# A graph network on one core: seven count passes in place of eight, and a re-cut first layer

## The chip, the core and the metric

The kernel runs on one core of a Trainium2 chip. Its time is the device time of one execution in microseconds (us). The core's engines are TensorE (PE; its weight loads are listed apart, as PEld), VectorE (DVE), ScalarE (ACT), GpSimd (POOL) and SyncE (SP), each with its own program in order; they meet at semaphores. PE writes its results to the eight banks of PSUM; everything else lies in SBUF.

## What is computed

There are 6250 nodes with 256 features, 100000 edges sorted by their target node, and 500 edge types. The layers, cut to what matters here:

```python
# layer 0
m     = clifford_linear(h[src] * rel[type], msg_w, msg_b)      # one message an edge
m     = m * sigmoid(rel[type] @ gate_w + gate_b) * (deg_src[src] * deg_dst[dst]) ** -0.5
h_agg = segment_sum(m, dst)
x     = layernorm(x + clifford_linear(h + h_agg, upd_w, upd_b))
# layers 1, 2, 3: the same edges, no types
mean  = segment_sum(h[src], dst) / max(deg, 1)
h     = relu(mean @ Wl.T + bl + h @ Wr.T)                       # no relu in layer 3
out   = layernorm(x + h3)
```

## The kernel before

**Chunks and quads.** A chunk is 128 edges, a quad four chunks (`GC`): 782 chunks, 196 quads (`NG`). Since the edges are sorted, a quad touches a narrow range of targets.

**Layer 0** runs one slot of a written-out loop per quad (plus 11 slots behind the last). POOL gathers the four chunks' source rows and one chunk's relation rows with five indirect DMAs (L1485, L1491) into a ring of four quads; it waits for `s_free`, which VectorE raises when a quad's rows are used up (L1761). For the other three chunks PE makes the relation rows from type one-hots (L1992) that ScalarE and VectorE build (L1599, L1613, L1771); chunk 1's go to bank 0, chunk 2's to bank 1, chunk 3's to bank 7. VectorE multiplies relation rows by source rows (`message`, L1757), one instruction a chunk, and builds the target one-hots (L1738); PE sums the messages by target (`sums`, L2008). Each third quad closes a window, which is turned and added into the aggregate.

**Counts.** The same loop prepares layers 1 to 3. For the targets from node `D0` on it makes a dense matrix of edge counts (source by target, bf16): for each chunk behind `C0`, VectorE makes two one-hots (`count_hots`: L1795, 128 wide, and L1796, 832 wide), PE multiplies them (L2041), ScalarE copies the product out of PSUM (`stage_count`, L1656) and VectorE adds it into a ring (`count_add`, L1815). Pieces of the ring are stored to HBM and cleared for reuse (L1806), 64 columns at a time. `counts_at` spreads the chunks over two positions of each slot: all but the last of a quad's in the first, the last in the second.

**Blocks.** A block is 128 nodes, 49 in all. In layer 0 a block starts at the earliest each third slot: `product` (PE, L2104), then on VectorE `degrees` (L1852 to L1854) and `take` (L1870: the message bias times the sum of the edge weights, plus PE's sum; L1873: times the degree factor, plus the node), then `turn` and `update` on PE, `give`, `moments` and `normalise` on VectorE.

**Layers 1 to 3** sum the neighbours in two ways. Targets below `D0` go the sparse way: POOL gathers rows (four indirect DMAs a quad, L1485, ring of four), ScalarE and VectorE split them into two parts (`row_highs` L1622, `row_lows` L1827; the latter frees the ring's place through `s_row_lo`), PE sums by one-hots (`sums`, L2015, eight matmuls a quad). Targets from `D0` on go the dense way, in `PASSES` passes of 512 target columns (the last 256): for each pass and each block of source nodes, a unit of four matmuls (`dense_unit`, L2055) of the split node rows (L1632, L1835) with the widened counts (L1635). `unit_slot` spreads the units evenly over the slots of the sparse quads, up to ten slots before the last (`EARLY`). A block's `product` and `take` (L2104, L2077, L1884) come in the slot after its last window or pass; in layer 3 a block starts at the earliest ten slots after the fifth before it.

The order of the work on each engine is fixed by these loops; each engine runs its list in order.

Of the kernel before, what the change touches and what calls it, by code (L numbers as in the profile page):

```python
# [44 lines left out]
P = 128  # L45
# [7 lines left out]
COUNT_HOTS = 3  # L53
SEG_RING = 1024
ACT_HOTS = 3
POOL_REL = ((0,),)
PASSES, PASS_COLS, LAST_COLS = 8, 512, 256
# [21 lines left out]
def gnn_program(nc, x, src, dst, typ, rel, msg_w, msg_b, upd_w, upd_b, gate_w, gate_b,  # L79
# [68 lines left out]
    with ExitStack() as ctx:  # L148
# [3 lines left out]
        def sb(name, shape, dt=F32, scope=None):  # L152
            return (scope or ctx).enter_context(nc.sbuf_tensor(name, shape, dt))

        bank = [ctx.enter_context(nc.psum_tensor(f"bank{i}", [P, 512], F32)) for i in range(8)]
# [16 lines left out]
                 "staged": STAGES * KEYS // 2, "lo_hot": COUNT_HOTS * P // 2, "key_hot": COUNT_HOTS * KEYS // 2}  # L172
# [1058 lines left out]
        def one_round_layer(k):  # L1231
# [125 lines left out]
            with ExitStack() as tmp:  # L1357
# [20 lines left out]
                if first:  # L1378
# [15 lines left out]
                    lo_hot = lent_seg("lo_hot").bitcast(BF16).rearrange("p (r w) -> p r w", r=COUNT_HOTS)  # L1394
# [82 lines left out]
                with nc.Block() as block:  # L1477
# [234 lines left out]
                    def _(dve):  # L1712
# [31 lines left out]
                        def message(g, c):  # L1744
                            if c >= chunks_of(g):
                                return
                            if c == 0:
                                dve.wait_ge(s_rows[g % ring], rows_full(g))
                                if g >= MSGS:
                                    dve.wait_ge(s_seg, g - MSGS + 1)  # L1750
                            if c in pool_rel(g):
                                relation = rel_rows[:, g % ring, pool_rel(g).index(c), 0:D + 1]
                            else:
                                r = products(g) + c - len(pool_rel(g))
                                dve.wait_ge(s_rel_mm, r + 1)
                                relation = relation_bank[r % 3][:, 0:D + 1]
                            dve.tensor_tensor(msg[:, g % MSGS, c, 0:D + 1], relation,  # L1757
                                              rows[:, g % ring, c, 0:D + 1], ALU.mult).then_inc(s_msg, 1)
                            if c == chunks_of(g) - 1:
                                dve.wait_ge(s_msg, GC * g + c + 1)  # L1760
                                dve.sem_inc(s_free, 1)  # L1761
# [27 lines left out]

                        def count_hots(i):  # L1790
# [4 lines left out]
                            dve.tensor_scalar(lo_hot[:, slot, :], iota_b[:, :], src_lo[:, i:i + 1], None, ALU.is_equal)  # L1795
# [117 lines left out]
                        if first:  # L1913
                            for i in counts_at(0) + counts_at(1):
                                count_hots(i)
# [282 lines left out]
```

## Time and profile before

| | |
|---|---|
| median of three runs | 3449.13 us (3446.71 to 3449.34) |
| the profiled execution | 3449.99 us, of which the trace spans 3447.5 |
| busy share of the span | PE 87%, PEld 74%, DVE 72%, ACT 68%, POOL 62% |
| granted TensorE clock, mean | 0.941 |
| DMA | 575.72 MB, 167 GB/s |

Busy is the share of the span in which an engine had an instruction running; instructions of one engine overlap a little, so the pitch from start to start can be shorter than the duration. An idle time is put down to what ended it ("releaser"); "issue" is a time that waits for nothing the profile shows, a name such as DVEq the sequencer of that engine.

### The profile page before, as it was taken

To read this page: it belongs to the slowest core of one execution; us is meant where nothing else is said; L and a number is where in the kernel's file an instruction comes from. 1 tells how busy PE (TensorE), PEld (TensorE's weight loads), DVE (VectorE), ACT (ScalarE), POOL (GpSimd) and SP (SyncE) were. 2 spreads that over 40 slices of the span, in tenths; PEclk is the share of its full clock that TensorE was granted. 3 is DMA by queue.
4 is the path that set the end of the run, shared out by engine and by line. 5 is a ranking of instruction groups with operands and counts; after the bars stand their busy time and mean duration, and the time that the engine had idled before them with its cause. 6 is when DMAs were issued, how large, how long until landed. Compare 5 with 4: busy or idle time off the path is not lost. (4 is left out here: it accounts for less than half of the span.)

```text
span 3447.5 us, 55957 instructions
## 1 busy us (share of the span) xinstructions
PE 2986.8 (87%) x17027; PEld 2548.7 (74%) x17027; DVE 2496.2 (72%) x5700; ACT 2340.1 (68%) x4157; POOL 2138.9 (62%) x1993
## 2 busy tenths in 40 slices
PE   5558888888888889888699999889999969999985
PEld 4457777777777777777488888768888857888774
DVE  7868888888888888888566565746665656666676
ACT  1057777777777777777388787668877838777761
POOL 6267777777777777777265555656555556555551
PEclk6579999999999999999799999989999989999997
DMA  4255656555555555656476665476565547666542
GB/s 133 79 133 158 159 158 162 151 152 164 152 159 158 160 155 156 166 152 164 147 246 186 189 185 178 139 248 200 176 190 187 167 143 250 190 197 196 180 141 76
DMA packets 345442, 575.72 MB, mean 167 GB/s; under 512 B 44709, under 2 KB 242678, under 8 KB 345142
## 3 DMA queue, kind: packets, MB, share of 16 engines
q1 hardware_dynamic: 249753, 316.82, 29.8%
q0 software_dynamic: 91872, 252.80, 26.3%
q8 instruction: 143, 2.34, 0.3%
q10 hardware_dynamic: 3517, 2.48, 0.3%
q14 instruction: 157, 1.29, 0.1%
HBM read 487.13 MB, written 84.78 MB: 166 GB/s over the span
## 5 line engine op out<-in xcount | busy, mean ns | idle before, releaser
L1485 POOL DMA_INDIRECT rows_arena<-table_h,src_idx x936 | 996.5, 1065 | 736.1 <-DVE row_pairs L1827 391.8
L2055 PE MATMUL bank<-wide_counts,h_pairs 128*128 128x512 f32 (+1 forms) x4704 | 1061.3, 382 | 66.3 <-ACT wide_counts L1635 46.5
L1485 POOL DMA_INDIRECT rows_arena<-table_scaled_x,src_idx x782 | 870.7, 1113 | 376.4 <-issue 252.9
L2055 PEld LDWEIGHTS bank<-wide_counts,h_pairs 128*128 128x128 f32 x4704 | 844.4, 191 | 226.8 <-issue 71.2
L1992 PE MATMUL bank<-rel_pairs,ftype_hot 125*128 125x258 f32 x4688 | 726.8, 303 | 50.6 <-ACT ftype_hot L1613 50.6
L1835 DVE TENSOR_TENSOR h_pairs<-rows_arena,h_pairs 128x512 fp32r<-128x512 f32 x600 | 400.0, 682 | 411.2 <-ACT h_pairs L1632 408.9
L1992 PEld LDWEIGHTS bank<-rel_pairs,ftype_hot 125*128 125x128 f32 x4688 | 636.1, 195 | 83.1 <-ACT ftype_hot L1613 50.7
L1635 ACT CAST wide_counts<-rows_arena 128x1024 fp32r<-128x1024 bf16 (+1 forms) x600 | 635.1, 1058 | 21.0 <-DMA rows_arena<-edge_counts 20.5
L1656 ACT CAST rows_arena<-bank 128x448 bf16<-128x448 f32 (+1 forms) x940 | 427.4, 507 | 219.1 <-DVE fcount L1815 127.4
L1632 ACT CAST h_pairs<-rows_arena 128x512 fp32r<-128x512 f32 x600 | 367.7, 613 | 293.3 <-PE bank L2055 246.6
L1613 ACT ACTIVATE ftype_hot<-rows_arena,ones 125x384 fp32r<-125x384 f16 x588 | 318.6, 607 | 133.9 <-PE bank L1992 133.2
L2041 PE MATMUL bank<-rows_arena 128*128 128x448 bf16 (+1 forms) x940 | 250.8, 349 | 175.9 <-ACT rows_arena L1656 135.3
L1827 DVE TENSOR_TENSOR row_pairs<-rows_arena,row_pairs 128x1024 fp32r<-128x1024 f32 x234 | 282.4, 1208 | 141.1 <-ACT row_pairs L1622 136.4
L2008 PE MATMUL bank<-rows_arena 128*128 128x258 f32 x1564 | 375.1, 382 | 0.0
L1815 DVE TENSOR_TENSOR fcount<-fcount,rows_arena 128x832 bf16 x470 | 276.3, 588 | 129.1 <-issue 48.7
L1599 ACT ACTIVATE rows_arena<-rows_arena,type_neg 125x384 f16<-125x384 int32 x588 | 320.3, 618 | 46.8 <-DMA rows_arena<-in_edge_type_dram 46.6
L2015 PE MATMUL bank<-row_pairs,rel_pairs 128*128 128x256 f32 x1872 | 288.5, 298 | 54.3 <-DVE row_pairs L1827 54.1
L2008 PEld LDWEIGHTS bank<-rows_arena 128*128 128x128 f32 x1564 | 294.2, 192 | 51.8 <-issue 0.9
L2015 PEld LDWEIGHTS bank<-row_pairs,rel_pairs 128*128 128x128 f32 x1872 | 247.9, 195 | 70.0 <-issue 66.6
L1622 ACT CAST row_pairs<-rows_arena 128x1024 fp32r<-128x1024 f32 x234 | 245.0, 1048 | 79.6 <-DMA rows_arena<-table_h,src_idx 60.0
L1757 DVE TENSOR_TENSOR rows_arena<-bank,rows_arena 128x257 f32<-128x257 f32 x586 | 227.0, 413 | 22.7 <-PE bank L1992 22.2
L2104 PE MATMUL bank<-wT_msg,arena 128*128 128x256 f32 x784 | 217.4, 401 | 23.7 <-DVEq L1899 11.8
(186 smaller groups left out, 3103.2 us busy)
## 6 DMA issues: line engine op xcount, KB each, us to landing
rows_arena<-edge_counts SPq DMA_DIRECT2D x273, 512.0 KB, 3.8
edge_counts<-fcount SPq DMA_DIRECT2D x60, 832.0 KB, 7.3
rows_arena<-in_edge_type_dram SPq DMA_DIRECT2D x195, 187.5 KB
rows_arena<-table_h SPq DMA_DIRECT2D x36, 512.0 KB, 7.2
rows_arena<-table_h,src_idx POOLq DMA_INDIRECT x936, 3.5
rows_arena<-table_scaled_x,src_idx POOLq DMA_INDIRECT x782
table_h<-chunk_info SPq DMA_DIRECT2D x96, 128.0 KB, 4.0
rows_arena<-edge_counts SPq DMA_DIRECT2D x39, 256.0 KB, 3.0
```

What stands on the lines that cost most here:

```text
L1485: pool.indirect_dma_start(out=rows[:, g % ring, c, :], out_offset=None, in_=table[:, :], in_offset=bass.IndirectOffsetOnAxis(ap=src_idx[:, ...
L1599: last = act.activation(type_off[:, kk, 0:n], types_i[:, g % TYPES, 0:n], ACT.Abs, bias=type_neg[:, kk:kk + 1])
L1613: last = act.activation(type_hot[:, g % 2, kk, 0:n], type_off[:, kk, 0:n], ACT.Relu, bias=ones[0:RP, 0:1], scale=-1.0)
L1632: act.copy(h_pairs[:, v % HALVES, 0, 0:n, :], h_res[:, b:b + n, :]).then_inc(s_half_hi, 1)
L1635: act.copy(wide_counts[:, v % HALVES, 0:n, 0:cols], count_tile[:, t % ATILES, 0:cols, b % HTILE:b % HTILE + n].rearrange("p c b -> p b c") ...
L1656: last = act.copy(staged[:, i % STAGES, lo:hi, :].rearrange("p t w -> p (t w)"), bank[2 + h][:, 0:(hi - lo) * KEY_W])
L1827: dve.tensor_tensor(row_pairs[:, g % ROW_PAIRS, 1, :, :], rows[:, g % ring, :, :], row_pairs[:, g % ROW_PAIRS, 0, :, :].bitcast(F32), ALU. ...
L1835: dve.tensor_tensor(h_pairs[:, v % HALVES, 1, 0:n, :], h_res[:, b:b + n, :], h_pairs[:, v % HALVES, 0, 0:n, :].bitcast(F32), ALU.subtract) ...
L1992: last = pe.matmul(relation_bank[r % 3][:, 0:RW], type_hot[:, g % 2, kk, i * P:(i + 1) * P], rel_pairs[:, kk, part, :], start=(kk == 0 and ...
L2008: last = pe.matmul(seg_bank[w % 2][:, 0:sum_cols], hot[:, g % HOTS, c, :], msg[:, g % MSGS, c, 0:sum_cols], start=(g % GW == 0 and c == 0) ...
L2015: last = pe.matmul(seg_bank[w % 2][:, 0:sum_cols], hot[:, g % HOTS, c, :], row_pairs[:, g % ROW_PAIRS, part, c, :], start=(g % GW == 0 and ...
L2055: last = pe.matmul(bank[2 + h][:, 0:cols_of(w)], h_pairs[:, v % HALVES, part, b % HALF, h * P:(h + 1) * P], wide_counts[:, v % HALVES, b % ...
```

## The change

- `PASSES` goes from 8 to 7. From the code: `D0` moves from node 2410 to 2922, the sparse quads of layers 1 to 3 from 78 to 94, the dense units of a layer from 392 to 343, the counted chunks from 470 to 406, the 64-column stores from 60 to 52.
- `counts_at` now deals the counted chunks evenly over the two positions. Before, 78 quads counted three chunks (two in the first position); now 14 do, the rest two.
- Banks 0 and 1 become one tensor, so that one VectorE product makes the messages of chunks 1 and 2 (`paired_message`). Its place in the slot is behind `count_add`.
- One VectorE comparison makes the 128-wide one-hots of a whole quad (`lo_hots`) from a ring of two quads.
- The copy of the weight sum (L1852) and the bias step of `take` (L1870) go; PE adds the bias into `product`'s sum by a matmul with one row of contraction.

```diff
-PASSES, PASS_COLS, LAST_COLS = 8, 512, 256
+PASSES, PASS_COLS, LAST_COLS = 7, 512, 256
...
-        bank = [ctx.enter_context(nc.psum_tensor(f"bank{i}", [P, 512], F32)) for i in range(8)]
+        bank01 = ctx.enter_context(nc.psum_tensor("bank01", [P, 2, 512], F32))
+        bank = [bank01[:, 0, :], bank01[:, 1, :]]
...
-                quad = [i for i in range(ND if first else 0) if i * NG // ND == position // 2]
-                return quad[-1:] if position % 2 else quad[:-1]
+                return [i for i in range(ND if first else 0) if i * 2 * NG // ND == position]
...
+                        def paired_message(g):
+                            n = min(2, chunks_of(g) - 1)
+                            if n > 0:
+                                dve.wait_ge(s_rel_mm, products(g) + n)
+                                dve.tensor_tensor(msg[:, g % MSGS, 1:1 + n, 0:D + 1], bank01[:, 0:n, 0:D + 1],
+                                                  rows[:, g % ring, 1:1 + n, 0:D + 1], ALU.mult).then_inc(s_msg, n)
...
+                        def lo_hots(g):
...
+                                if of_older:
+                                    dve.wait_ge(s_count, of_older[-1] + 1)
+                                dve.tensor_tensor(lo_hot[:, g % 2, 0:n, :],
+                                                  iota_b[:, :].unsqueeze(1).to_broadcast([P, n, P]),
+                                                  src_lo[:, i:i + n].unsqueeze(2).to_broadcast([P, n, P]), ALU.is_equal)
...
-                            dve.tensor_scalar(lo_hot[:, slot, :], iota_b[:, :], src_lo[:, i:i + 1], None, ALU.is_equal)
...
-                            dve.tensor_copy(s_sum[:, b:b + 1], pick_bank[:, 0:1])
...
-                                step(dve.scalar_tensor_tensor(out=vec[:, b % 2, :], in0=bias["msg"][:, :],
-                                                              scalar=s_sum[:, b:b + 1], in1=ps,
-                                                              op0=ALU.mult, op1=ALU.add))
-                                dve.scalar_tensor_tensor(out=vec[:, b % 2, :], in0=vec[:, b % 2, :],
+                                dve.scalar_tensor_tensor(out=vec[:, b % 2, :], in0=ps,
...
                                 if s < NG:
-                                    message(s, 0)
+                                    gathered_message(s)
                                 for b in at(s, 1):
                                     degrees(b)
-                                if s < NG:
-                                    message(s, 1)
                                 for i in counts_at(2 * s - 2):
                                     count_add(i)
+                                if s < NG:
+                                    paired_message(s)
                                 for b in at(s, 3):
                                     give(b)
+                                lo_hots(s + 1)
                                 for i in counts_at(2 * s + 2):
                                     count_hots(i)
                                 if s < NG:
-                                    message(s, 2)
-                                if s < NG:
-                                    message(s, 3)
+                                    last_message(s)
                                     window_hots(s)
...
+                            if first:
+                                for at in parts:
+                                    last = pe.matmul(sum_bank(j)[:, 0:D], seg_ring[0:1, at:at + P], bias["msg"][0:1, :],
+                                                     start=False, stop=(at == parts[-1]))
```

## Rows read from the trace of the kernel before

**Rows 1.** Busy time by stretch: layer 0's quads, layer 1, layer 3's end

```profile
core 0: us, PE busy (x) PEld busy (x) DVE busy (x) ACT busy (x) POOL busy (x), PEclk, DMA share, GB/s
175.00:1641.00 1466.00, 1255.96 (x7822) 1078.53 (x7823) 1228.23 (x3396) 1058.42 (x2289) 1068.41 (x977) 0.97 0.58 156
...
1698.00:2263.00 565.00, 528.91 (x2734) 451.81 (x2734) 341.88 (x549) 421.80 (x602) 336.28 (x314) 0.96 0.61 188
...
3377.00:3447.50 70.50, 40.11 (x170) 31.53 (x170) 45.74 (x141) 9.76 (x36) 0.00 (x0) 0.84 0.20 65
```

**Rows 2.** Waits, whole span: engine and line, waited for, total, times, longest

```profile
POOL rows_arena L1485 <- DVE row_pairs L1827: 391.8, 142, 6.8
...
POOL rows_arena L1485 <- DVEq L1761: 123.5, 78, 8.6
...
DVE fcount L1815 <- DVE fcount L1806: 38.8, 46, 0.8
...
DVE rows_arena L1757 <- PE bank L1992: 22.2, 17, 5.8
```

**Rows 3.** Lines by form: shapes, count, busy us, mean ns, idle before

```profile
L1485 POOL DMA_INDIRECT rows_arena<-table_h,src_idx x936 | 996.5, 1065 | 736.1 <-DVE row_pairs L1827 391.8 <-issue 241.2 <-POOLq L697 103.1
...
L2055 PE MATMUL bank<-wide_counts,h_pairs 128*128 128x512 f32 x4116 | 983.7, 395 | 60.8 <-ACT wide_counts L1635 46.5 <-DVEq L1848 13.5
...
L1485 POOL DMA_INDIRECT rows_arena<-table_scaled_x,src_idx x782 | 870.7, 1113 | 376.4 <-issue 252.9 <-DVEq L1761 123.5
...
L2015 PE MATMUL bank<-row_pairs,rel_pairs 128*128 128x256 f32 x1872 | 288.5, 298 | 54.3 <-DVE row_pairs L1827 54.1
...
L2104 PE MATMUL bank<-wT_msg,arena 128*128 128x256 f32 x784 | 217.4, 401 | 23.7 <-DVEq L1899 11.8 <-DVEq L1888 10.8 <-DVE arena L1785 0.9
...
L1491 POOL DMA_INDIRECT rows_arena<-table_relations,type_idx x196 | 199.6, 1018 | 59.7 <-issue 59.7
...
L1738 DVE TENSOR_TENSOR rows_arena<-iota_w,dst_local 128x512 f32<-128x512 f32 x196 | 135.8, 693 | 29.8 <-DVE rows_arena L1757 2.0
...
L604 DVE TENSOR_TENSOR lo_hot<-iota_rep,idx_h 128x1024 bf16<-128x1024 bf16 x97 | 73.1, 754 | 8.8 <-PE bank L659 8.7
...
L1806 DVE TENSOR_SCALAR fcount<-fcount 128x3328 bf16<-128x3328 bf16 x56 | 61.3, 1094 | 0.0
...
L1870 DVE SCALAR_TENSOR_TENSOR rows_arena<-bias_msg,s_sum,bank 128x256 f32<-128x256 f32 x49 | 23.3, 476 | 2.0 <-ACT ddst L1688 1.8
```

**Rows 4.** Timeline in layer 0: start, duration (us), what, idle before

```profile
902.38 0.59 DVE L1815 TENSOR_TENSOR fcount<-fcount,rows_arena 128x832 bf16 x1 [0.98 <-DVE fcount L1815]
...
903.91 0.25 DVE L1795 TENSOR_SCALAR rows_arena<-iota_b,chunk_info 128x128 bf16<-128x128 bf16 x1
904.08 0.43 DVE L1796 TENSOR_SCALAR rows_arena<-iota_key,chunk_info 128x832 bf16<-128x832 f16 x1
...
904.43 0.75 DVE L1757 TENSOR_TENSOR rows_arena<-bank,rows_arena 128x257 f32<-128x257 f32 x2
...
905.36 0.53 PE L2041 MATMUL bank<-rows_arena 128*128 128x448 bf16 x2
...
906.27 0.60 DVE L1815 TENSOR_TENSOR fcount<-fcount,rows_arena 128x832 bf16 x1
...
906.78 0.25 DVE L1795 TENSOR_SCALAR rows_arena<-iota_b,chunk_info 128x128 bf16<-128x128 bf16 x1
```

**Rows 5.** Timeline of POOL: the first and the last gather of layers 1 and 3

```profile
1698.37 0.94 POOL L1485 DMA_INDIRECT rows_arena<-table_h,src_idx  x1 [55.14 <-POOLq L697]
...
2236.44 0.94 POOL L1485 DMA_INDIRECT rows_arena<-table_h,src_idx  x1 [0.30 <-issue]
...
2824.33 0.94 POOL L1485 DMA_INDIRECT rows_arena<-table_h,src_idx  x1 [24.19 <-POOLq L697]
...
3374.79 0.95 POOL L1485 DMA_INDIRECT rows_arena<-table_h,src_idx  x1 [0.30 <-issue]
```

**Rows 6.** Timeline of VectorE: first and last of layer 3's 17 takes behind its gathers

```profile
3380.09 0.48 DVE L1884 SCALAR_TENSOR_TENSOR chunk_info<-bank,rdeg,chunk_info 128x256 f32<-128x256 f32 x1
...
3437.22 0.48 DVE L1884 SCALAR_TENSOR_TENSOR chunk_info<-bank,rdeg,chunk_info 128x256 f32<-128x256 f32 x1 [0.85 <-DMA chunk_info<-table_h]
```

More of the change, by code:

```diff
@@ L53 @@
 COUNT_HOTS = 3
+QUAD_COUNTS = 3
 SEG_RING = 1024
@@ L153, in sb @@
             return (scope or ctx).enter_context(nc.sbuf_tensor(name, shape, dt))
-        bank = [ctx.enter_context(nc.psum_tensor(f"bank{i}", [P, 512], F32)) for i in range(8)]
+        bank01 = ctx.enter_context(nc.psum_tensor("bank01", [P, 2, 512], F32))
+        bank = [bank01[:, 0, :], bank01[:, 1, :]]
+        bank += [ctx.enter_context(nc.psum_tensor(f"bank{i}", [P, 512], F32)) for i in range(2, 8)]
         arena_w = {"raw": 3 * EB * P, "rawf": 3 * EB * P, "w_raw": 6 * DH * D, "blades": 8 * C, "rel_sb": RK * D,
@@ L1302, in counts_at, with lo_place @@
             def counts_at(position):
-                quad = [i for i in range(ND if first else 0) if i * NG // ND == position // 2]
-                return quad[-1:] if position % 2 else quad[:-1]
+                return [i for i in range(ND if first else 0) if i * 2 * NG // ND == position]
+            def lo_place(i):
+                g = next(g for g in range(NG) if i in counts_at(2 * g) + counts_at(2 * g + 1))
+                return g % 2, i - (counts_at(2 * g) + counts_at(2 * g + 1))[0]
             halves = ((0, HT0), (HT0, TPW))
@@ L1742, in window_hots @@
                                               ALU.is_equal).then_inc(s_hot_d, 1)
[L1744 to L1761, printed above, removed]
@@ new lines, in rows_landed, with give_rows_back, gathered_message @@
+                        def rows_landed(g):
+                            dve.wait_ge(s_rows[g % ring], rows_full(g))
+                            if g >= MSGS:
+                                dve.wait_ge(s_seg, g - MSGS + 1)
+                        def give_rows_back(g):
+                            dve.wait_ge(s_msg, GC * g + chunks_of(g))
+                            dve.sem_inc(s_free, 1)
+                        def gathered_message(g):
+                            rows_landed(g)
+                            dve.tensor_tensor(msg[:, g % MSGS, 0, 0:D + 1], rel_rows[:, g % ring, 0, 0:D + 1],
+                                              rows[:, g % ring, 0, 0:D + 1], ALU.mult).then_inc(s_msg, 1)
+                            if chunks_of(g) == 1:
+                                give_rows_back(g)
@@ new lines, in paired_message @@
+                        def paired_message(g):
[4 more added lines that the diff above has]
+                                                  rows[:, g % ring, 1:1 + n, 0:D + 1], ALU.mult).then_inc(s_msg, n)
+                                if chunks_of(g) == 1 + n:
+                                    give_rows_back(g)
@@ L1763, in type_last, with last_message @@
+                        def last_message(g):
+                            if chunks_of(g) == GC:
+                                dve.wait_ge(s_rel_mm, products(g) + GC - 1)
+                                dve.tensor_tensor(msg[:, g % MSGS, GC - 1, 0:D + 1], bank[7][:, 0:D + 1],
+                                                  rows[:, g % ring, GC - 1, 0:D + 1], ALU.mult).then_inc(s_msg, 1)
+                                give_rows_back(g)
                         def type_last(g):
@@ L1913, in _ @@
                         if first:
+                            lo_hots(0)
                             for i in counts_at(0) + counts_at(1):
@@ L2040, in count_product @@
                             for h, (lo, hi) in enumerate(halves):
-                                last = pe.matmul(bank[2 + h][:, 0:(hi - lo) * KEY_W], lo_hot[:, i % COUNT_HOTS, :],
+                                quad_slot, place = lo_place(i)
+                                last = pe.matmul(bank[2 + h][:, 0:(hi - lo) * KEY_W], lo_hot[:, quad_slot, place, :],
                                                  key_hot[:, i % COUNT_HOTS, lo * KEY_W:hi * KEY_W], start=True, stop=True)
@@ L2104, in product @@
                                 last = pe.matmul(sum_bank(j)[:, 0:D], agg[:, h, b * P:(b + 1) * P],
-                                                 w_l[:, h, :], start=(h == 0), stop=(h == DH - 1))
+                                                 w_l[:, h, :], start=(h == 0), stop=(h == DH - 1 and not first))
+                            if first:
+                                for at in parts:
+                                    last = pe.matmul(sum_bank(j)[:, 0:D], seg_ring[0:1, at:at + P], bias["msg"][0:1, :],
+                                                     start=False, stop=(at == parts[-1]))
                             last.then_inc(s_a, 1)
```

8 lines of the change are left out of this document (6 added, 2 removed).

## The prediction

> **What bounds the kernel now.** I read the busy time by stretch first, then the waits of each stretch, then the durations by form, and last the timeline of a few slots.
>
> Layer 0's quads take 1466 us, 7.48 us each. VectorE is busy for 1228 of them, TensorE for 1256, and POOL's 978 gathers for 1068 [rows 1]. No engine looks full. The waits decide. VectorE's idle time is mostly its own: the add behind a clear waits for the clear (38.8 us), the second of two adds in a row waits 0.98 us for the first, while for TensorE's relation rows the messages wait only 22.2 us in 196 quads [rows 2, 4]. So VectorE's list, with its own pauses, sets the pace. POOL waits for it: 123.5 us on the returned rows (`s_free`) [rows 2]. POOL is close behind: 1070.3 us of gathers over 978 is 1.094 us, and 0.30 us of issue stands ahead of each [rows 3, 5], so 978 x 1.394 = 1364 us. That is the floor of layer 0 as long as a gather keeps its length: 102 us below today. TensorE's floor is its 1256.
>
> In layer 1 TensorE is busy for 529 of 565 us [rows 1]; it sets the pace until the dense units are done. POOL gathers from 1698.4 to 2237.4, 539 us, but its 312 gathers need only 312 x (1.065 + 0.30) = 426 [rows 3, 5]; in the three layers it waits 391.8 us for `row_lows` to give rows back [rows 2]. Layer 2 repeats this. In layer 3 the gathers span 551 us, and behind the last one follow 17 takes from 3380.1 to 3437.2, 3.57 us apart [rows 5, 6]: the end of the kernel is a queue of blocks, with TensorE at 40 of 70 us [rows 1].
>
> **Layer 0, VectorE.** A counted chunk costs, from start to start, 0.17 us (L1795), 0.35 (L1796) and 0.51 (L1815) [rows 4]: 64 fewer are 64 x 1.03 = 66 us. Sixty-four quads no longer have two adds in one position; the pause of 0.98 us between them [rows 4] is worth 0 to 63 us, as not every pair shows it; I take 20. Eight clears go: 8 x (1.094 + 38.8/46) = 15 us [rows 2, 3]. Two messages of 257 elements take 0.75 us back to back, one VectorE product of 512 takes 0.69 [rows 3, 4]: 196 x 0.06 = 12 us, or 27 if the two did not overlap (0.41 each); I take 15. The bias step goes: 49 x 0.476 = 23 us [rows 3]; the tiny copy I count at nothing. The narrow one-hots come out even. Removed are 406 x 0.17 = 69 us. A two-tensor product of 257 elements has a pitch near 0.35 us by the pair above, and a quad's comparison is 256 wide: 196 x 0.35 = 69. The bounds are 0.25 us (the row it replaces, a gain of 20) and 0.50 (a loss of 29). Sum: 66 + 20 + 15 + 15 + 23 = 139 us, from 1466 to 1327.
>
> The removed comparison does 128 elements in 0.25 us and the wide one 832 in 0.43, so the marginal element is far cheaper than in the two-tensor form, 512 in 0.69 [rows 3, 4]. The Trainium skill says why (VectorE: DVE Perf Modes, the perf-mode tier table): a one-tensor compare on 16-bit data can run four elements a cycle, a two-tensor operation two at most, and one with float32 operands one. By that the merged comparison wins only the fixed cost of an instruction; the rows agree, and the sum would not change.
>
> **Layer 0, the others.** TensorE loses 64 count products of 0.53 us (34 us) [rows 4] and gains 56 bias products (49 blocks, seven of them in two parts). The trace has no matmul with one row of contraction over 256 columns; the nearest are `product`'s, 217.4/784 = 0.28 us [rows 3], two entries for each float32 matmul: at most 56 x 0.55 = 31 us, at least nothing. I take 31: TensorE stays at 1253. They lie behind the two matmuls of `product`, ahead of the signal for `degrees`, which comes a slot later. POOL stays at 1364. The new waits: the paired message needs two relation products where its first half needed one, and stands behind `count_add`; behind it in line are `give`, both kinds of one-hots and the last message, and TensorE's next product for bank 0 waits for it. TensorE makes chunk 1's and 2's rows early in its slot and has chunk 3's, a count product and `sums` to do meanwhile, so I count this at nothing; without that cover it is one relation product a quad, about a third of a microsecond after what the count saves. `lo_hots` waits for counts two quads old, already done.
>
> So VectorE could go down 139 us, but POOL allows 102. With 1327, 1364 and 1253 within a tenth of each other and a block only every third or fourth slot, some of that is lost in unevenness: I take 90.
>
> **Layers 1 and 2.** The dense pass removes 196 matmuls of 983.7/4116 = 0.239 us, 47 us; the 16 added quads bring 128 of 288.5/1872 = 0.154 us, 20 us [rows 3]. TensorE: 27 us less. POOL: 16 x 4 x 1.365 = 87 us more, 513 in all where the stretch is 539: 26 us less at best. Both limits now coincide. Units come evenly and blocks in bursts of four to six, so neither will be reached: I take 14 for each layer, with 0 and 26 as bounds.
>
> **Layer 3.** The stretch of the gathers could fall from 551 to 513 by POOL. TensorE gains the 27, but by the schedule 35 blocks instead of 29 start before the dense work ends: 6 x about 2.5 us (nine `product`-like entries of 0.28 [rows 3]) = 15, so 12 remain. Then the queue: 9 blocks start past the last quad's slot, not 16; 7 x 3.57 = 25 us [rows 6]. Of 37 I take 33.
>
> **Sum.** 90 + 14 + 14 + 33 = 151 us. The profiled execution took 3450.0 (span 3447.5 and 2.5 around it), the median is 0.9 lower: 3450 - 151 = 3299, so 3298 us for the median.
>
> **Rivals.**
> - *Gathers stop being layer 0's floor.* Their mean of 1.094 us lies above the 0.94 of an undisturbed one [rows 3, 5], and VectorE's count work, which thins by a seventh, may be what stretches them. Then layer 0 gains the full 139, the later layers their 26 + 26 + 37: 3450 - 228 = 3222. Against it: the later layers' 1.065, without any counts, is hardly better [rows 3]. Chance 0.16. The Trainium skill speaks for it (SBUF — State Buffer, who interferes with whom): VectorE in a two-port mode, or with two SBUF inputs, shuts out POOL's own accesses, and the narrow comparison leaves the first group but joins the second.
> - *Near-ties cost more.* With three engines within a tenth, layer 0 gains half (45) and the later layers only the shorter queue (25): 3380. For it: TensorE's fullness today rests on POOL waiting 391.8 us [rows 2], which is to vanish. Chance 0.14.
> - *The pair holds TensorE up.* If its later place costs every quad the third of a microsecond above, 196 x 0.33 = 65 of the 90 are lost; with 61 from the later layers: 3364. The 22.2 us of waits [rows 2] speak against it. Chance 0.11.
> - *Slower: the added gathers don't fit.* If the 48 added quads stand on the path, 3 x 87 = 262 us, against 90 + 25: 3450 + 147 = 3597. It decides from the point where more than 115 of the 262 us find no room in POOL's waits, that is, where less than 147 of the 391.8 can be filled. Those waits are 142 single ones [rows 2], spread over the slots, so I give it 0.05.
> - Nothing moves: 0.02.
>
> **Numbers.** The forecast has 0.52, with a range of its own from 3260 to 3340. Down to 3215 most of the first rival is in, up to 3378 the third and half of the second; some 2 in 10 stay outside. A change below 0.2% (7 us) can't be told from none. Only the slower rival lies above: faster 0.93, same 0.02, slower 0.05.
>
> **What would show it.** Layer 0's quads in about 1376 us; the waits on `s_free` down from 123.5 to some 30 or less while gathers keep 1.09 us; the merged comparison near 0.4 us; the bias entries at most 0.28 us; in later layers waits for `row_lows` below 150 us in all, the gathers' stretch near 525 in layers 1 and 2; some ten takes behind the last gather. Wrong would be: messages that wait for TensorE in most quads (the pair), gathers far from 1.09 or 1.07 us, or a TensorE with idle time in every slot of the dense part.

## The result and the profile after

The changed kernel takes 3276.57 us (median of 8, 3268.13 to 3282.86) where the kernel before takes 3449.24 (8, 3443.65 to 3452.65): a ratio of 0.9501, 95% interval 0.9487 to 0.9515. That is 172.7 us less; the forecast was 151 less, and its range 3260 to 3340 us. The profiled execution took 3279.36 us, with a span of 3274.7.

The stretches of layer 0, layer 1 and the end, the answer to [rows 1]. Columns: window, its length, busy us and instructions of PE, PEld, DVE, ACT, POOL, the granted clock, DMA share, GB/s.

```profile
174.00:1539.00 1365.00, 1255.19 (x7832) 1076.79 (x7833) 1128.44 (x2715) 1005.16 (x2170) 1041.01 (x978) 0.97 0.60 163
1593.00:2123.00 530.00, 493.84 (x2625) 422.90 (x2626) 349.93 (x542) 397.87 (x563) 412.38 (x376) 0.96 0.65 201
3227.00:3274.70 47.70, 23.67 (x106) 19.06 (x105) 28.57 (x87) 6.87 (x24) 0.00 (x0) 0.82 0.20 66
```

In layer 0 TensorE has as much to do as before, VectorE 100 us less, in 101 us less time. In layer 1 POOL does 376 gathers in less time than 312 took.

The waits of the whole span, to [rows 2]. Columns: engine and line, what it waited for, total us, times, longest.

```profile
DVE fcount L1851 <- issue: 55.6, 81, 2.0
...
PE bank L2024 <- DVE rows_arena L1775: 35.3, 29, 3.2
...
POOL rows_arena L1492 <- DVEq L1760: 31.5, 21, 8.5
...
DVE fcount L1851 <- DVE fcount L1842: 30.4, 36, 0.9
...
DVE rows_arena L1775 <- PE bank L2024: 23.0, 18, 9.4
```

POOL's wait for returned rows in layer 0 (L1760) fell from 123.5 to 31.5 us. One wait is new: TensorE's relation rows (L2024) wait 35.3 us for the paired message (L1775) to empty banks 0 and 1. The paired message waits 23.0 us for them in turn, as the messages before waited 22.2.

The costs by form, to [rows 3]. Columns: shapes, count, busy us, mean ns, then the idle time before them and what ended it.

```profile
L1492 POOL DMA_INDIRECT rows_arena<-table_h,src_idx x1128 | 1236.0, 1096 | 451.7 <-issue 361.1 <-POOLq L700 80.9 <-DVE row_pairs L1863 9.6
...
L1492 POOL DMA_INDIRECT rows_arena<-table_scaled_x,src_idx x782 | 841.3, 1076 | 301.7 <-issue 270.2 <-DVEq L1760 31.5
...
L1498 POOL DMA_INDIRECT rows_arena<-table_relations,type_idx x196 | 199.7, 1019 | 59.7 <-issue 59.7
...
L1775 DVE TENSOR_TENSOR rows_arena<-bank,rows_arena 128x514 f32<-128x514 f32 x195 | 133.7, 686 | 25.1 <-PE bank L2024 23.0 <-DVE fcount L1857 1.6
...
L1823 DVE TENSOR_TENSOR rows_arena<-iota_b,chunk_info 128x256 bf16<-128x256 bf16 x182 | 75.8, 417 | 1.5
...
L1842 DVE TENSOR_SCALAR fcount<-fcount 128x3328 bf16<-128x3328 bf16 x48 | 51.9, 1082 | 0.0
...
L2141 PE MATMUL bank<-bias_msg,rows_arena 1*128 1x256 f32 x112 | 39.3, 442 | 0.0
```

In the later layers the gathers' wait for `row_lows` is gone (391.8 to 9.6 us), while each gather became longer (1065 to 1096 ns). In layer 0 a gather became shorter (1113 to 1076 ns for the node rows).

First and last gather of layer 0, layer 1 and layer 3 in POOL's timeline, to [rows 5]. Columns: start, duration, what, idle before and its releaser.

```profile
174.93 1.19 POOL L1492 DMA_INDIRECT rows_arena<-table_scaled_x,src_idx  x1 [38.65 <-issue]
...
1537.55 1.20 POOL L1498 DMA_INDIRECT rows_arena<-table_relations,type_idx  x1 [0.30 <-issue]
...
1593.34 0.94 POOL L1492 DMA_INDIRECT rows_arena<-table_h,src_idx  x1 [54.60 <-POOLq L700]
...
2121.77 0.95 POOL L1492 DMA_INDIRECT rows_arena<-table_h,src_idx  x1 [0.30 <-issue]
...
2696.47 0.94 POOL L1492 DMA_INDIRECT rows_arena<-table_h,src_idx  x1 [26.33 <-POOLq L700]
...
3225.45 0.95 POOL L1492 DMA_INDIRECT rows_arena<-table_h,src_idx  x1 [0.30 <-issue]
```

First and last of the ten takes behind the last gather in VectorE's timeline, to [rows 6]:

```profile
3231.05 0.48 DVE L1916 SCALAR_TENSOR_TENSOR chunk_info<-bank,rdeg,chunk_info 128x256 f32<-128x256 f32 x1
...
3263.05 0.48 DVE L1916 SCALAR_TENSOR_TENSOR chunk_info<-bank,rdeg,chunk_info 128x256 f32<-128x256 f32 x1
```

From such rows, where the time went (first start to end of the last gather; the mean gather of a stretch is the sum of its durations by their count):

| part | before, us | after, us | difference | mean gather, before and after | forecast |
|---|---|---|---|---|---|
| layer 0 | 1467.7 | 1363.8 | -103.9 | 1.094, 1.064 | -90 |
| layer 1 | 539.0 | 529.4 | -9.6 | 1.073, 1.097 | -14 |
| layer 2 | 539.0 | 523.6 | -15.4 | 1.073, 1.085 | -14 |
| layer 3 | 551.4 | 529.9 | -21.5 | 1.048, 1.106 | -8 |
| behind the last gather | 71.8 | 48.3 | -23.5 | | -25 |
| start and gaps | | | +1.2 | | 0 |

### The profile page after: what moved, and what is told of

Read it like the earlier page. It is cut to its first block and busy times, and to the rows that moved or that the text cites. A ratio compares the mean times of both kernels' runs of the same rounds, so it can differ in the third digit from the quotient of the medians.

```text
span 3274.7 us, 54693 instructions
## 1 busy us (share of the span) xinstructions
PE 2909.4 (89%) x16843; PEld 2485.1 (76%) x16843; DVE 2434.5 (74%) x5026; ACT 2223.9 (68%) x3945; POOL 2348.3 (72%) x2185
## 5 line engine op out<-in xcount | busy, mean ns | idle before, releaser
L1492 POOL DMA_INDIRECT rows_arena<-table_h,src_idx x1128 | 1236.0, 1096 | 451.7 <-issue 361.1
L1492 POOL DMA_INDIRECT rows_arena<-table_scaled_x,src_idx x782 | 841.3, 1076 | 301.7 <-issue 270.2
L2088 PE MATMUL bank<-wide_counts,h_pairs 128*128 128x512 f32 (+1 forms) x4116 | 941.9, 382 | 74.1 <-ACT wide_counts L1642 47.8
L2088 PEld LDWEIGHTS bank<-wide_counts,h_pairs 128*128 128x128 f32 x4116 | 731.5, 192 | 213.0 <-issue 79.1
L2024 PE MATMUL bank<-rel_pairs,ftype_hot 125*128 125x258 f32 x4688 | 714.3, 300 | 86.6 <-ACT ftype_hot L1620 50.9
L2024 PEld LDWEIGHTS bank<-rel_pairs,ftype_hot 125*128 125x128 f32 x4688 | 625.6, 194 | 141.8 <-issue 61.6
L1642 ACT CAST wide_counts<-rows_arena 128x1024 fp32r<-128x1024 bf16 (+1 forms) x525 | 549.7, 1047 | 17.7 <-DMA rows_arena<-edge_counts 17.5
L1863 DVE TENSOR_TENSOR row_pairs<-rows_arena,row_pairs 128x1024 fp32r<-128x1024 f32 x282 | 343.2, 1217 | 222.4 <-ACT row_pairs L1629 216.5
L1871 DVE TENSOR_TENSOR h_pairs<-rows_arena,h_pairs 128x512 fp32r<-128x512 f32 (+1 forms) x525 | 352.4, 683 | 207.6 <-ACT h_pairs L1639 204.2
L1663 ACT CAST rows_arena<-bank 128x448 bf16<-128x448 f32 (+1 forms) x812 | 367.8, 505 | 146.4 <-PE bank L2074 121.0
L1639 ACT CAST h_pairs<-rows_arena 128x512 fp32r<-128x512 f32 (+1 forms) x525 | 320.8, 611 | 193.6 <-PE bank L2088 148.6
L2047 PE MATMUL bank<-row_pairs,rel_pairs 128*128 128x256 f32 x2256 | 346.5, 298 | 64.9 <-DVE row_pairs L1863 64.2
L1851 DVE TENSOR_TENSOR fcount<-fcount,rows_arena 128x832 bf16 x406 | 238.0, 586 | 117.1 <-issue 55.6
L2074 PE MATMUL bank<-rows_arena 128*128 128x448 bf16 (+1 forms) x812 | 217.6, 350 | 42.7 <-ACT rows_arena L1663 29.7
L1498 POOL DMA_INDIRECT rows_arena<-table_relations,type_idx x196 | 199.7, 1019 | 59.7 <-issue 59.7
```

The costliest lines, as they stand in the source:

```text
L1492: pool.indirect_dma_start(out=rows[:, g % ring, c, :], out_offset=None, in_=table[:, :], in_offset=bass.IndirectOffsetOnAxis(ap=src_idx[:, ...
L1639: act.copy(h_pairs[:, v % HALVES, 0, 0:n, :], h_res[:, b:b + n, :]).then_inc(s_half_hi, 1)
L1642: act.copy(wide_counts[:, v % HALVES, 0:n, 0:cols], count_tile[:, t % ATILES, 0:cols, b % HTILE:b % HTILE + n].rearrange("p c b -> p b c") ...
L1663: last = act.copy(staged[:, i % STAGES, lo:hi, :].rearrange("p t w -> p (t w)"), bank[2 + h][:, 0:(hi - lo) * KEY_W])
L1863: dve.tensor_tensor(row_pairs[:, g % ROW_PAIRS, 1, :, :], rows[:, g % ring, :, :], row_pairs[:, g % ROW_PAIRS, 0, :, :].bitcast(F32), ALU. ...
L1871: dve.tensor_tensor(h_pairs[:, v % HALVES, 1, 0:n, :], h_res[:, b:b + n, :], h_pairs[:, v % HALVES, 0, 0:n, :].bitcast(F32), ALU.subtract) ...
```

## The experiments

The question was whether the terms of the sum are real, above all the 38 us counted for the re-cut of layer 0, and what sets the pace now.

**The passes alone.** The kernel before with one constant changed.

```diff
-PASSES, PASS_COLS, LAST_COLS = 8, 512, 256
+PASSES, PASS_COLS, LAST_COLS = 7, 512, 256
```

> The kernel before with seven passes and nothing else of the change. If POOL's gathers are the floor (theory), layer 0 loses the 66 + 20 + 15 us of VectorE's list that go with the counts and then meets the gathers: its stretch of gathers falls from 1468 to 1375-1400 us, the later layers do what they do in the changed kernel (72 us less in all), and the time is about 3300 us. If the re-cut of layer 0 is what lets it reach the floor (rival), layer 0 stays above 1420 and the time is 3330 or more.

3257.68 us, ratio 0.9443 (0.9427 to 0.9458). This is faster than the whole change by 19 us, and the intervals of the two ratios do not touch; both expectations were missed, as both had it at 3300 us or more. Layer 0's gathers span 1351.2 us, 12.6 less than in the changed kernel, and the gap to layer 1 is 47.0 instead of 54.6; the later layers (522.1, 530.7, 530.6) and the tail (49.5) are alike. Layer 0 by its window, and by the form of the later gathers:

```profile
173.00:1525.00 1352.00, 1222.23 (x7756) 1058.41 (x7757) 1155.27 (x3219) 1010.58 (x2182) 1045.05 (x978) 0.98 0.60 166
```
```profile
L1485 POOL DMA_INDIRECT rows_arena<-table_h,src_idx x1128 | 1237.4, 1097 | 445.3 <-issue 365.4 <-POOLq L697 73.1 <-DVE row_pairs L1827 6.8
```

VectorE is busy for 27 us longer than in the changed kernel and still done earlier; TensorE has 33 us less.

**The re-cut alone.** The changed kernel with eight passes and the counts dealt as before.

```diff
-PASSES, PASS_COLS, LAST_COLS = 7, 512, 256
+PASSES, PASS_COLS, LAST_COLS = 8, 512, 256
...
-                return [i for i in range(ND if first else 0) if i * 2 * NG // ND == position]
+                quad = [i for i in range(ND if first else 0) if i * NG // ND == position // 2]
+                return quad[-1:] if position % 2 else quad[:-1]
```

> The re-cut layer 0 (paired message, one narrow comparison a quad, bias on TensorE) with eight passes and the old dealing of the counts. Theory: VectorE's list is 15 + 23 us shorter, the later layers don't move: 3405-3420 us. Rival (the re-cut is most of layer 0's gain): layer 0 falls by 70 us or more, about 3375 or less.

3478.57 us, ratio 1.008 (1.0063 to 1.0096): 29 us slower than before, where both expectations had it faster. Nearly all of it lies in layer 0 (1467.7 to 1496.6); the later stretches are 539.1, 537.0 and 552.7. So the gain of the change is the seventh pass, and the re-cut takes some of it back. The new dealing of the counts isn't tested by itself; from the code, either dealing leaves 14 positions with two chunks when there are seven passes.

**The re-cut by its parts.** Four kernels of eight passes, each the kernel before with one part of the re-cut, timed in one series (before: 3447.89). First the bias on TensorE:

```diff
-                            dve.tensor_copy(s_sum[:, b:b + 1], pick_bank[:, 0:1])
...
-                                step(dve.scalar_tensor_tensor(out=vec[:, b % 2, :], in0=bias["msg"][:, :],
-                                                              scalar=s_sum[:, b:b + 1], in1=ps,
-                                                              op0=ALU.mult, op1=ALU.add))
...
+                                for at in parts:
+                                    last = pe.matmul(sum_bank(j)[:, 0:D], seg_ring[0:1, at:at + P], bias["msg"][0:1, :],
+                                                     start=False, stop=(at == parts[-1]))
```

> The kernel before, eight passes, with the bias on TensorE alone. As forecast in the sum: VectorE's list loses 23 us, 3420-3440 us. If the longer chain to degrees is what costs the re-cut its 29 us: 3460 or more. If it's the pair's place that costs (the theory now), this part is harmless: at most 3450.

3448.84 us, ratio 1.0 (0.9987 to 1.0013). The merged comparison of a quad:

```diff
-                            dve.tensor_scalar(lo_hot[:, slot, :], iota_b[:, :], src_lo[:, i:i + 1], None, ALU.is_equal)
...
+                                lo_hots(s + 1)
```

> The kernel before, eight passes, with one narrow comparison a quad alone. By the pitch of 0.39 us a quad in both kernels it is even: 3440-3458 us. If the two-tensor form, which keeps the gathers waiting, or its wait is the cost: 3465 or more.

3456.31 us, ratio 1.0023 (1.0012 to 1.0034). The paired message behind `count_add`:

```diff
-                                if s < NG:
-                                    message(s, 1)
                                 for i in counts_at(2 * s - 2):
                                     count_add(i)
+                                if s < NG:
+                                    paired_message(s)
```

> The kernel before, eight passes, with the paired message alone, behind count_add. Theory (the later place holds bank 0, TensorE waits 34 us of 1200 for it, and VectorE's reading of the chunk's column is no longer covered by a message): slower, 3465-3490 us. Rival (the merge saves its 15 us and the place costs nothing): 3430-3440.

3469.58 us, ratio 1.0076 (1.0051 to 1.0101). Two messages of one chunk each in the pair's place (the diff is against the pair's kernel); both still wait until both relation products are done:

```diff
-                                dve.tensor_tensor(msg[:, g % MSGS, 1:1 + n, 0:D + 1], bank01[:, 0:n, 0:D + 1],
-                                                  rows[:, g % ring, 1:1 + n, 0:D + 1], ALU.mult).then_inc(s_msg, n)
+                                for c in range(1, 1 + n):
+                                    dve.tensor_tensor(msg[:, g % MSGS, c, 0:D + 1], bank01[:, c - 1, 0:D + 1],
+                                                      rows[:, g % ring, c, 0:D + 1], ALU.mult).then_inc(s_msg, 1)
```

> As the run with the pair alone, but with two single messages in the pair's place. Theory (it is the place, not the merge): at least as slow as the pair, 3470-3500 us. Rival (one instruction over two banks is itself the cost): back to 3440-3455.

3475.02 us, ratio 1.0084 (1.0059 to 1.0108): as slow as the merged pair. Then the pair ahead of `count_add` (against the pair's kernel again), in a later series (before: 3452.05):

```diff
+                                if s < NG:
+                                    paired_message(s)
                                 for i in counts_at(2 * s - 2):
                                     count_add(i)
-                                if s < NG:
-                                    paired_message(s)
```

> As the run with the pair alone, eight passes, but the pair stands ahead of count_add, where chunk 1's message stood. Theory (the place costs, by holding bank 0 past count_add): the 22 us come back, 3435-3455 us. Rival (the pair costs wherever it stands, since it needs two relation products and gives bank 0 back only at its end): still 3462 or more.

3465.14 us, ratio 1.0046 (1.0031 to 1.006): the rival's outcome. The waits of these kernels from 300 to 1500 us, all in layer 0, tell what happens. The kernel before:

```profile
DVE fcount L1815 <- issue: 38.2, 69, 1.5
...
PE bank L2041 <- DVE rows_arena L1796: 32.1, 37, 2.7
...
DVE rows_arena L1757 <- PE bank L1992: 7.0, 8, 1.7
```

The bias on TensorE (its message is L1765, its relation rows L2008):

```profile
DVE rows_arena L1765 <- PE bank L2008: 27.1, 34, 2.2
```

The pair behind `count_add`:

```profile
PE bank L2028 <- DVE rows_arena L1776: 54.7, 45, 3.6
...
DVE fcount L1853 <- issue: 49.5, 64, 1.8
...
PE bank L2078 <- DVE rows_arena L1834: 7.6, 13, 2.8
```

Two messages in that place:

```profile
PE bank L2029 <- DVE rows_arena L1777: 43.8, 37, 3.3
```

The pair ahead of `count_add`:

```profile
PE bank L2078 <- DVE rows_arena L1834: 48.5, 46, 3.4
...
DVE rows_arena L1776 <- PE bank L2028: 29.4, 37, 1.9
```

The bias: VectorE works 20 us less in this window (999 for 1020), and the messages wait 20 us more for TensorE's relation rows (27.1 for 7.0), while TensorE works 33 us more (1078 for 1045). The profiled execution was the longest of its ten, 3456.87 us.

The pair: in the late place TensorE waits 54.7 us for bank 0 to be read with the merged instruction, and 43.8 with two. So the place costs, and the merge gains nothing that shows. Chunk 2's message stands earlier there than it did and chunk 1's later; no run moved one alone. Not all of that wait is new idle time, as TensorE's wait for the wide one-hots (L1796 before, L1834 here) fell from 32.1 to 7.6 us. `count_add` also stands idle longer ahead of its start (issue, 38.2 to 49.5). In the early place the wait for bank 0 is gone, but the pair, which needs two relation products, waits 29.4 us for them, where in the kernel before all messages together wait 7.0; TensorE waits 48.5 for the wide one-hots, and the pair still costs 11 to 21 us. How the rest divides between the two places isn't settled: the two intervals just overlap.

The merged comparison costs 4 to 12 us where it was counted at nothing. Its gathers are a little longer (mean 1.106 against 1.094 us in layer 0), but the pair's kernel, which has no merged comparison, has longer ones still (1.114). The cause of this cost is open.

**What sets layer 0's pace.** The changed kernel, and then the kernel with seven passes alone, with the relation rows gathered only in the first four quads, so that POOL has four gathers a quad and not five.

```diff
-                            for i, c in enumerate(pool_rel(g)):
+                            for i, c in enumerate(pool_rel(g) if g < ring else []):
```

> The changed kernel; relation rows are gathered for the first four quads only, later quads multiply by the rows that lie there, so POOL issues four gathers a quad in layer 0 and not five. Theory (gathers set layer 0's pace): the stretch leaves the floor and falls from 1364 us toward VectorE's list, 1300-1335; the time is 3220-3250 us. Rival (VectorE or TensorE sets the pace already): less than 10 us of change, 3267 or more.

> Seven passes alone (3258 us, layer 0's gathers in 1351), with relation rows gathered for the first four quads only, so that later quads multiply by the rows that lie there. With the re-cut the same edit left 1351 us, the pace of VectorE and TensorE. Theory (the re-cut lengthens that pace by about 29 us, which the gathers hide in part): 1318-1335 us here and 3225-3243 in all. Rival (the re-cut's loss lies in the gathers or the layer's end, the pace is the same): 1345 or more, 3250 or more.

With the re-cut: 3263.45 us, ratio 0.9473 (0.9453 to 0.9492), layer 0's gathers in 1351.5 us with 262.7 us of waiting for returned rows. Without it: 3251.74 us, ratio 0.9434 (0.9418 to 0.945), 1338.5 us with 253. The first came out between its two expectations. The second's stretch lies between them too, but its time in the rival's range (3250 or more), and it isn't told from the seven passes alone in time. So with a fifth of the gathers away layer 0 loses only 12 or 13 us: VectorE and TensorE hold it at 1351 us with the re-cut and 1338 without (no run says how they share this), and neither is below what the gathers need by themselves (978 x 1.364 = 1334 in the changed kernel). Busy times in 300 to 1400 us, re-cut first:

```profile
300.00:1400.00 1100.00, 1033.78 (x6470) 886.05 (x6469) 919.55 (x2258) 822.20 (x1782) 725.17 (x635) 0.99 0.55 148
```
```profile
300.00:1400.00 1100.00, 1013.46 (x6431) 877.43 (x6430) 952.48 (x2695) 828.92 (x1793) 728.30 (x641) 0.99 0.55 148
```

The re-cut takes 33 us of work off VectorE and puts 20 on TensorE, which is busy for 94% of the time. Which part of the re-cut costs the 12 or 13 us with seven passes isn't shown: the parts were tried with eight.

**What sets the later layers' pace.** The changed kernel with three gathers of a quad's four in layers 1 to 3.

```diff
-                            for c in range(chunks_of(g)):
+                            for c in range(chunks_of(g) if first else GC - 1):
```

> The changed kernel; layers 1 to 3 gather three of a quad's four chunks, the fourth's sums use the rows that lie there. Theory (gathers set the pace of the later layers): POOL needs 282 x 1.39 = 392 us a layer, TensorE takes over at about 512 of 529: 12-18 us less in each layer, 3225-3245 us. Rival (TensorE sets it already, POOL is just as full): less than 10 us in all, 3267 or more.

3221.32 us, ratio 0.9343 (0.9327 to 0.9358), a little below the expected 3225 to 3245. The stretches shrink to 507.8, 508.0 and 510.3 us, and the waits for `row_lows` are back:

```profile
L1492 POOL DMA_INDIRECT rows_arena<-table_h,src_idx x846 | 926.8, 1095 | 704.3 <-DVE row_pairs L1863 404.3 <-issue 195.1 <-POOLq L700 104.9
```

So the gathers set the pace of the later layers in the changed kernel, and the next limit lies 16 to 22 us below.

**Shorter VectorE instructions.** A gather that starts while a long VectorE instruction with two SBUF inputs runs is stretched (last section). The kernel of seven passes alone with `row_lows` cut into its four chunks; the ring's place is freed by the last, as before.

```diff
-                            dve.tensor_tensor(row_pairs[:, g % ROW_PAIRS, 1, :, :], rows[:, g % ring, :, :],
-                                              row_pairs[:, g % ROW_PAIRS, 0, :, :].bitcast(F32),
-                                              ALU.subtract).then_inc(s_row_lo, 1)
+                            for c in range(0, GC, 1):
+                                last = dve.tensor_tensor(row_pairs[:, g % ROW_PAIRS, 1, c:c + 1, :], rows[:, g % ring, c:c + 1, :],
+                                                         row_pairs[:, g % ROW_PAIRS, 0, c:c + 1, :].bitcast(F32),
+                                                         ALU.subtract)
+                            last.then_inc(s_row_lo, 1)
```

> Seven passes alone (3258 us), and row_lows cut from one VectorE instruction of 1024 elements into four of 256. Theory (a gather that starts under a VectorE instruction with two SBUF inputs waits for its end): a gather waits for 0.4 us at most where it waited up to 1.2, the mean of layers 1 to 3 falls from 1.10 to 1.00-1.03 us, each layer is 10-18 us shorter until TensorE sets the pace: 3205-3235 us. Rival (the long gathers have another cause, and VectorE only gets longer): mean 1.08 or more, 3255-3275 us.

3232.16 us, ratio 0.9357 (0.933 to 0.9383): the fastest whole kernel of the study, 26 us below the seven passes alone and 44 below the change. The stretches are 515.8, 515.8 and 526.1 us with mean gathers of 1.036, 1.028 and 1.095:

```profile
L1485 POOL DMA_INDIRECT rows_arena<-table_h,src_idx x1128 | 1187.9, 1053 | 466.6 <-issue 354.8 <-POOLq L697 70.3 <-DVE row_pairs L1828 41.5
...
L1828 DVE TENSOR_TENSOR row_pairs<-rows_arena,row_pairs 128x256 fp32r<-128x256 f32 x1128 | 401.0, 418 | 173.4 <-ACT row_pairs L1622 167.3
```

VectorE does more work for it (401.0 us against 343.2 in 282 long instructions of the changed kernel). Layer 3's gathers stay at 1.095 because of twelve that take 1.6 to 4.6 us: they hold 21.7 of the 56.1 us by which the layer's gathers exceed 0.946 us each. Layers 1 and 2 exceed it by 33.7 and 31.0, and none of their gathers takes over 1.47. The longest, in POOL's timeline:

```profile
2937.31 4.60 POOL L1485 DMA_INDIRECT rows_arena<-table_h,src_idx  x1 [0.31 <-issue]
```

and the first and last of the VectorE instructions beside it:

```profile
2936.78 1.43 DVE L1828 TENSOR_TENSOR row_pairs<-rows_arena,row_pairs 128x256 fp32r<-128x256 f32 x4
...
2940.40 0.68 DVE L1738 TENSOR_TENSOR rel_pairs<-iota_w,dst_local 128x512 fp32r<-128x512 f32 x1
```

From 2936.78 to 2941.09 VectorE has no pause, all of it instructions with two SBUF inputs, and the gather ends 0.8 us behind the last. In layer 1 the gathers that start beside such a quarter (61 of them) take 1.05 us in the mean, though the next quarter follows at once there too; why the twelve aren't let in earlier is open.

The same with `half_lows` and the later layers' window one-hots cut too:

```diff
+                            for c in range(n):
+                                last = dve.tensor_tensor(h_pairs[:, v % HALVES, 1, c:c + 1, :], h_res[:, b + c:b + c + 1, :],
+                                                         h_pairs[:, v % HALVES, 0, c:c + 1, :].bitcast(F32),
+                                                         ALU.subtract)
+                            last.then_inc(s_half_lo, 1)
```

> As the run before it, and half_lows and the later layers' window one-hots cut in two as well. Theory: another 0.02-0.03 us off the mean gather, but TensorE sets the pace by then and VectorE has more to issue: within 10 us of the run before it. Rival (gathers still set the pace): 10-20 us less again.

3234.27 us, ratio 0.9369 (0.9344 to 0.9393): means of 1.022, 1.018 and 1.088, and no further time. The gathers are hardly the limit any more.

## Why the prediction was right, and where not

**Layer 0: the size came out near, by two errors of opposite sign.** The sum had VectorE's list go down by 101 us for the seventh pass (counts, pauses, clears) and by 38 for the re-cut (merged messages 15, bias 23), capped by POOL at 102, of which 90 were taken. The passes alone gave 116.5 (1467.7 to 1351.2), more than the 101 counted for them: VectorE's busy time fell by 73 us, TensorE's by 34, and no run says which of these, or the shorter gathers, gave the rest. The re-cut cost 12.6 of them again and 7.6 in the gap behind the layer, and 28.9 in the layer with eight passes. The step that failed is "merged messages 15 + bias step 23": it took a saving of VectorE's busy time for a saving on the path. The busy time did fall, by 33 us in 1100; but VectorE and TensorE pass work to each other within a slot, and with eight passes waits of one for the other came in its place. That the time fell within the range is in part luck: the passes alone, with no re-cut, took 3257.7 us, below the 3260 at its end.

**The floor of the gathers was not fixed.** 978 x 1.394 = 1364 took a gather at 1.094 us. After the change it is 1.064, and with the passes alone 1.069, so the floor is 978 x 1.364 to 1.369, about 1334 to 1339. The step that failed is "as long as a gather keeps its length". Layer 0 with the passes alone ends 12 us above the floor, the loss to unevenness that was taken; with the re-cut it ends 30 above. This is the first rival in part. The rows of the last section agree with the Trainium skill's rule cited there (SBUF — State Buffer, who interferes with whom), but not with the rival's reason, thinner count work: see the end of that section.

**The pair held TensorE up, as the third rival said, at a smaller price.** The rival had 65 us of the 90. The pair alone cost 18 to 35 us with eight passes, and the place named in the forecast (behind `count_add`, TensorE's next product waiting for bank 0) is where the wait of 54.7 us appeared. The cover that the forecast named, chunk 3's rows, a count product and `sums`, was not enough.

**The narrow one-hots.** The merged comparison takes 417 ns, near the 0.4 expected. On the path it cost 8 us with eight passes, within the bounds of 20 gained and 29 lost.

**TensorE's bias.** The bound of 0.28 us an entry was too low: 39.3 us over 112 entries is 0.35. TensorE's busy time in layer 0 stayed at 1255, where 1253 was forecast.

**Layers 1 and 2.** 9.6 and 15.4 us for 14 each. The working holds: the added quads found room in POOL's waits, 391.8 us of which 9.6 are left. But the floor was priced with a gather of 1.065 us; with POOL hardly waiting it is 1.097 and 1.085, and 376 x 1.397 and 1.385 are 525 and 521 us, against 529.4 and 523.6 measured. That the gathers and not TensorE are now the limit is shown by leaving one of four out.

**Layer 3.** The queue was right: 23.5 us for 25, with ten takes behind the last gather where some ten were forecast. The stretch gave 21.5 us where 12 were allowed and 8 taken (33 for both). The step that failed is the limit put on it, TensorE's 27 us less 15 for blocks that start earlier: the gathers waited 0.6 us for `row_lows` in layer 3, so TensorE held nothing up, and the stretch is 376 x (1.106 + 0.30) = 529 us, the gathers' own.

**The slower rival** (added gathers that don't fit) did not occur, and near-ties cost the 12 to 30 us above.

## What to carry to other kernels

Where two engines hand work to each other inside a loop, an instruction taken off one of them is worth something only if the other doesn't become the one waited for: change each part alone before the parts go in together, as a large gain (the seventh pass) can hide a loss (the re-cut). A merged instruction that waits for the later of two inputs, or reads its banks later, has to be priced by who waits for it and not by its duration. When gathers issued by GpSimd set the pace, look at which VectorE instruction runs as each starts, and cut long ones that read two operands from SBUF. Look then whether short ones follow each other without a pause, as a gather can be held by the whole run of them.

## What the runs showed of the hardware

A gather takes 0.95 us when no VectorE instruction runs at its start (121 gathers in 300 to 1500 us, all 0.94 or 0.95), and often more when one does. From the changed kernel's POOL timeline in layer 1:

```profile
1698.12 0.95 POOL L1492 DMA_INDIRECT rows_arena<-table_h,src_idx  x1 [0.30 <-issue]
1699.38 1.99 POOL L1492 DMA_INDIRECT rows_arena<-table_h,src_idx  x1 [0.30 <-issue]
...
1702.93 0.95 POOL L1492 DMA_INDIRECT rows_arena<-table_h,src_idx  x1 [0.30 <-issue]
```

and VectorE's in the same stretch:

```profile
1699.33 1.23 DVE L1863 TENSOR_TENSOR row_pairs<-rows_arena,row_pairs 128x1024 fp32r<-128x1024 f32 x1 [2.79 <-ACT row_pairs L1629]
...
1702.50 0.48 DVE L1916 SCALAR_TENSOR_TENSOR chunk_info<-bank,rdeg,bias_b1l 128x256 f32<-128x256 f32 x1
1703.01 0.42 DVE L1919 TENSOR_TENSOR chunk_info<-chunk_info,bank 128x256 f32<-128x256 f32 x1
```

The gather at 1699.38 starts 0.05 us into `row_lows` and takes 1.04 us longer, though 1.18 us of that instruction were left; the one at 1702.93 runs beside two instructions that each read one input from PSUM (`bank`) and keeps its length. Layer 0 of the changed kernel from 300 to 1500 us, the gathers grouped by the one VectorE instruction that ran as they started (from the timelines of both engines; the rows left out are smaller or like these):

| VectorE instruction | inputs | gathers | time it had left, mean us | gather, mean us |
|---|---|---|---|---|
| none | | 121 | | 0.95 |
| `count_add`, L1851 | two in SBUF | 107 | 0.36 | 1.19 |
| window one-hots, L1745 | two in SBUF | 48 | 0.39 | 1.25 |
| first message, L1765 | two in SBUF | 42 | 0.22 | 1.13 |
| merged comparison, L1823 | two in SBUF | 21 | 0.32 | 1.13 |
| wide one-hot, L1832 | one in SBUF, 16 bits | 111 | 0.17 | 1.00 |
| clear, L1842 | one in SBUF, 16 bits | 10 | 0.76 | 1.45 |
| `normalise`, L1942 | one in SBUF, 32 bits | 19 | 0.23 | 1.95 |
| paired message, L1775 | PSUM and SBUF | 56 | 0.33 | 0.95 |
| last message, L1784 | PSUM and SBUF | 39 | 0.23 | 0.95 |

In the means, instructions with two SBUF inputs stretch a gather by about the time that they have left, less some 0.1 us; the two messages that read PSUM stretch nothing. One input is not harmless by itself: beside the long clear of 16-bit counts a gather grows by 0.50 us. What follows without a pause can count as well: behind `normalise` come the first message and, for 18 of the 19 gathers, a `count_add` or a clear, and the gather outlasts them too (2.34 us for the one at 782.43).

The Trainium skill (SBUF — State Buffer, who interferes with whom) says that a VectorE instruction with two SBUF inputs contends with a GpSimd one that reads SBUF, and (its summary of rules for kernel authors) that the one that issues second is blocked until the first finishes. The trace agrees for a gather that starts second, less the 0.1 us. Cutting `row_lows` in four, which brought the mean gather of layers 1 and 2 from about 1.09 to 1.03 us, is the experiment on it.

Why layer 0's gathers became shorter is open. Beyond 0.946 us each they took 145.1 us in all before, 119.9 with the passes alone and 115.8 in the changed kernel. With 64 counted chunks fewer there are 64 `count_add` fewer to start beside; yet with the passes alone the gathers that start beside `count_add` rose from 132 with 37.8 us of this to 159 with 46.5, while those beside the window one-hots fell from 151 with 42.7 to 111 with 21.0 (each gather counted at the VectorE instruction that started last before it and still ran). So what changed is which instructions the gathers fall beside, and not only how many there are.
